# The row one-hots of layer 0's count products, laid out tile by tile instead of twelve tiles interleaved

### What does this kernel compute?

```python
h = jnp.maximum(_layernorm(x, axis=-1), 0.0)
msg = jax.nn.relu(h[src] + edge_attr)
agg = jax.ops.segment_sum(msg, dst, num_segments=N_NODES)
h = (1.0 + eps) * h + agg
x = x + relu(h @ W1 + b1) @ W2 + b2
```

### Which lines change?

The one-hots are stored as (tile, row) instead of (row, tile). The stationary operand of a count product was 128 elements at a step of 12 (24 bytes) and is now 128 elements side by side. The VectorE instruction that fills it has the same 768 elements per partition, but another order: before, its innermost run was six tiles, written to six neighbouring places, with six values of `SLO`; now it is 128 rows, with one value of `SLO` repeated over them. `iota_lo` is laid out to match. Nothing else is changed.

```diff
-        iota_lo = sb("iota_lo", [P, P, HALF], bf16)
+        iota_lo = sb("iota_lo", [P, HALF, P], bf16)
...
-        HOT = narrow(el_flat)[:, 0:2 * SLOT].rearrange("p (two s j) -> p two s j", two=2, j=STILES)
+        HOT = narrow(el_flat)[:, 0:2 * SLOT].rearrange("p (two j s) -> p two j s", two=2, j=STILES)
...
-            nc.gpsimd.iota(iota_lo[:], [[1, P], [0, HALF]], base=0, channel_multiplier=0, allow_small_or_imprecise_dtypes=True).then_inc(s_pre, 1)
+            nc.gpsimd.iota(iota_lo[:], [[0, HALF], [1, P]], base=0, channel_multiplier=0, allow_small_or_imprecise_dtypes=True).then_inc(s_pre, 1)
...
             def row_onehots(at, c, par, j0):
 
                 dve.wait_ge(s_pair, c * PAIRS + (CREDIT - PAIRS))
-                here = SLO[:, bass.ds(at + j0, HALF)].unsqueeze(1).to_broadcast([P, P, HALF])
-                nc.vector.tensor_tensor(HOT[:, par, :, j0:j0 + HALF], iota_lo[:], here, ALU.is_equal).then_inc(s_slo, 1)
+                here = SLO[:, bass.ds(at + j0, HALF)].unsqueeze(2).to_broadcast([P, HALF, P])
+                nc.vector.tensor_tensor(HOT[:, par, j0:j0 + HALF, :], iota_lo[:], here, ALU.is_equal).then_inc(s_slo, 1)
...
-                        rows_here = HOT[:, cc % 2, :, bass.ds(rows_at[2 * pair + w] + k, 1)].rearrange("p s a -> p (s a)")
+                        rows_here = HOT[:, cc % 2, bass.ds(rows_at[2 * pair + w] + k, 1), :].rearrange("p a s -> p (a s)")
```

### What does the profiler show before the change?

How to read it: one execution, slowest core, us unless ns; L and a number is a source line. 1 busy time by engine, 2 the same in 40 slices (tenths; PEclk the granted TensorE clock), 3 DMA queues, 4 the chain that set the end, 5 groups by cost and what they waited for, 6 DMA issues and landing times.

```text
span 3320.9 us, 66534 instructions
## 1 busy us (share of the span) xinstructions
PE 2841.8 (86%) x18215; PEld 2251.7 (68%) x18216; DVE 1934.0 (58%) x3785; ACT 1293.1 (39%) x3028; POOL 2010.7 (61%) x1949
## 2 busy tenths in 40 slices
PE   5898998898999985999968878888888888888888
PEld 2777777777777774898847666666666665666554
DVE  6676777777777755333340466556555555555554
ACT  3444444444444435100053445334333433343313
POOL 3677777777777771777702777565556464646500
PEclk8999989999999987999987899999999999999999
DMA  5455555555545543777704446555555554555534
GB/s 141 129 164 170 162 170 162 162 169 161 172 162 172 163 146 90 199 212 206 202 1 128 131 120 166 144 151 140 147 141 149 143 148 134 155 140 147 143 100 136
DMA packets 510091, 496.06 MB, mean 149 GB/s; under 512 B 50029, under 2 KB 438087, under 8 KB 509831
## 3 DMA queue, kind: packets, MB, share of 16 engines
q1 hardware_dynamic: 431128, 286.66, 30.3%
q0 software_dynamic: 61568, 126.21, 14.6%
q10 hardware_dynamic: 17264, 81.73, 6.2%
HBM read 396.32 MB, written 98.09 MB: 149 GB/s over the span
## 4 chain that ended last, share of the span: by engine, by line
PE 32%; DVE 5%; issue 5%; ACT 3%; DMA 2%; POOL 2%; DVEq 1%; ACTq 0%; SPq 0%; POOLq 0%
PE PS L2725 11%; PE PS L2712 5%; PE PS L2664 5%; PE PS L2667 5%; ACT MSG L1297 2%; PE PS L2675 2%; DVE AD L2131 2%; POOL HT L1007 1%; PE PS L2747 1%; DMA HT<-table,IDX 1%; DVE AD L2097 1%; PE PS L2554 1%; DMA table<-G 0%; DVE MSG L2091 0%; PE PS L2764 0%
## 5 line engine op out<-in xcount | busy, mean ns | idle before, releaser
L942 POOL DMA_INDIRECT G<-table,IDX x832 | 908.9, 1092 | 287.8 <-issue 269.6
L1007 POOL DMA_INDIRECT HT<-table,IDX x624 | 613.5, 983 | 329.9 <-issue 195.0
L2419 PE MATMUL PS<-EL 128*128 128x196 bf16 x3200 | 611.5, 360 | 16.9 <-DVE EL L1841 16.5
L1163 ACT CAST HT<-PS 128x392 bf16<-128x392 f32 x800 | 388.1, 485 | 518.4 <-PE PS L2419 516.3
L2419 PEld LDWEIGHTS PS<-EL 128*128 x3200 | 452.4, 145 | 125.2 <-issue 35.8
L2725 PE MATMUL PS<-H,rels 128*128 128x448 bf16 x1232 | 358.1, 374 | 121.2 <-DVE AD L2131 119.4
L2387 PE MATMUL PS<-OH,MSG 128*128 128x128 f32 x1664 | 362.2, 302 | 105.7 <-ACT MSG L1157 73.2
L1297 ACT ACTIVATE MSG<-PS 128x512 f32<-128x512 f32 x208 | 124.2, 597 | 787.4 <-PE PS L2667 781.6
L1007 POOL DMA_INDIRECT G<-table,IDX x208 | 205.6, 988 | 336.2 <-issue 173.4
L2091 DVE TENSOR_TENSOR MSG<-MSG,PS 128x512 f32<-128x512 f32 x208 | 142.7, 687 | 429.0 <-ACT MSG L1297 423.4
L2387 PEld LDWEIGHTS PS<-OH,MSG 128*128 128x128 f32 x1664 | 287.9, 213 | 145.7 <-issue 73.9
(11 more groups left out here) (279 smaller groups left out, 4706.4 us busy)
## 6 DMA issues: line engine op xcount, KB each, us to landing
counts<-HT ACTq DMA_DIRECT2D x100, 784.0 KB
H<-counts SPq DMA_DIRECT2D x154, 448.0 KB, 4.2
HT<-counts SPq DMA_DIRECT2D x119, 448.0 KB, 3.6
EA<-dst_line SPq DMA_DIRECT2D x208, 256.0 KB
EA<-in_edge_attr_dram SPq DMA_DIRECT2D x207, 256.0 KB
G<-table,IDX POOLq DMA_INDIRECT x1300
EA<-hl_table SPq DMA_DIRECT2D x208, 64.0 KB
HT<-table,IDX POOLq DMA_INDIRECT x624
```

The lines of the kernel that those rows point to most:

```text
L942: nc.gpsimd.indirect_dma_start(G[:, slot, :], None, (table[0], table[2])[n], bass.IndirectOffsetOnAxis(IDX[:, slot:slot + 1], 0)).then_inc ...
L1007: nc.gpsimd.indirect_dma_start(ring(s)[:, k, :], None, table[2], bass.IndirectOffsetOnAxis(IDX[:, at:at + 1], 0)).then_inc(s_gath[s % RING ...
L1163: nc.scalar.copy(STAGE[:, cc % 2, :, pair * 2 * DW:(pair + 1) * 2 * DW].rearrange("p b (w d) -> p b w d", w=2), PS[:, 4 + pair % 4, 0:2 * ...
L2419: last = nc.tensor.matmul(to, rows_here, KEY[:, pair % 4, :, 2 * w + k], start=k == 0, stop=k == 1)
```

### How long did it take before?

| what | value |
|---|---|
| time, median of 3 runs (lowest to highest) | 3314.4 us (3310.19 to 3321.29) |
| the profiled execution's own time, its span | 3322.74 us, 3320.9 us |
| busy over the span: PE, PEld, DVE, ACT, POOL | 86%, 68%, 58%, 39%, 61% |
| row one-hots L1836 on DVE, first and last start | 104.2 us, 1218.5 us |
| row one-hots L1836, min/median/max | 549/590/743 ns |
| count products L2419, first and last start | 110.2 us, 1220.4 us |

### What happened to the run time?

Change in run time: +0.57%.

The change made the kernel slower: 3333.97 us (median of 7 runs, 3328.06 to 3341.06) against 3312.73 us (7 runs), ratio 1.0057, 95% interval 1.0042 to 1.0071. The measured time lies outside the forecast range of 3275 to 3326 us, on the side that was given a chance of 0.17.

The account below looks back on a forecast made before the run. The prediction took GpSimd's gathers and their issue to bound the count stretch. It weighed 20 us gained or lost in gather contention and a longer VectorE loop (3336 us), and named 3306 us without an explicit sum, range 3275 to 3326.

Parts of the forecast that it names:

- the side that was given a chance of 0.17: The forecast's outcome that the whole kernel gets slower by over 0.3%; chance 0.17.
- GpSimd sets the pace and not TensorE: Between about 104 and 1220 us, GpSimd's gathers and issue fill 199.6 of 200 us; TensorE needs 4.96 of 5.56 us per group.
- what TensorE gains from side-by-side weights is worth nothing: In the count stretch, faster weight loads are mostly hidden, and TensorE's gain only becomes waiting for gathers.
- 150 us as the sum if the loads were on the path: 3200 weight loads on TensorE, each 47 ns shorter, from 145 towards 98 ns.
- the fill takes an estimated 950 ns: VectorE's row one-hots, if repeating one value costs the fast rate: 950 instead of 625 ns, 0.33 us more per group.
- VectorE has room: In the count stretch, VectorE's work per group grows from 4.0 to 4.3 us and still fits into 5.56.
- a slower but less greedy fill: Row one-hots on VectorE contend less with GpSimd's gathers, taking away a fifth of their excess: 20 us gained.
- the gathers' excess: On GpSimd, 139 ns per gather of mean over median, 116 us over 832 gathers, likely contention with other engines.
- That second case: The row one-hots hold GpSimd longer, and as much is lost as the other direction gains: 20 us.
- the first: The less greedy row one-hots take a fifth of the contention off GpSimd's gathers: 20 us gained.
- the loop from the accumulator's addition to the next products: VectorE's 0.33 us per group lands on this loop with little slack; a third shows in 200 groups: 3336 us.

### Why was the prediction wrong?

**The main cause.** GpSimd sets the pace of layer 0 by its indirect gathers, and a gather that begins while a VectorE instruction with two SBUF inputs is running ends only 0.82 us behind that instruction's end; left alone it takes 0.94 us. The change made one such instruction, the fill of the row one-hots, longer: 0.96 instead of 0.62 us, 200 times. The gathers held behind it lost 25.3 us instead of 9.4 us, and the first 800 gathers took 1148.6 us instead of 1130.1 us. These 18.5 us are 0.56% of the time of before; the kernel got slower by 0.57%. With the fill as slow as that and in the same place, but with one of its two inputs in PSUM, the kernel was back at the time of before (ratio 1.0000, 0.9985 to 1.0015), and no gather was held behind it. With the fill fast again (556 ns) in the new layout it was back too (0.9993, 0.9980 to 1.0007).

Point by point:

- That GpSimd sets the pace and not TensorE: right. In every kernel tried GpSimd is full, and its first 800 gathers take 992 us of undisturbed gathers and issue, 13 to 19 us of idle time, and the time gathers are held, whether that is 121 or 687 us.
- That what TensorE gains from side-by-side weights is worth nothing: right. Loads went from 145 to 111 ns, products from 180 to 175 ns apart; the new layout with a fast fill gained nothing. The forecast gave 150 us as the sum if the loads were on the path; this was never there: most of a load is hidden, and 5 ns of the 34 show in the step from product to product.
- That the fill takes an estimated 950 ns if repeating one value costs it the fast rate: right, 956 ns. The Trainium skill says in "VectorE: DVE Perf Modes", section "What auto-detection actually checks", that the packed mode wants every tensor in 16 bits with a step of 1 or -1. The trace agrees: an innermost run of one repeated value costs it (956 ns), and a run of two neighbouring copies restores it (556 ns).
- That VectorE has room, 4.3 of 5.56 us per group, so the longer fill still fits: right, and beside the point. VectorE was busy 151 to 157 of 200 us after the change. The room of an engine says whether it becomes the bottleneck, not what it does to the bottleneck.
- That a slower but less greedy fill takes a fifth of the gathers' excess away, a gain of 20 us: this is the step that failed, and it gave the forecast its sign. The forecast saw that gathers took 139 ns more than their shortest, put it down to contention, and named both directions, with 20 us lost if the fill held GpSimd longer. That second case is what happened, with the right size (18.5 us), but the time and the chances went by the first. What holds a gather is an instruction with two SBUF inputs, for as long as it runs, so the slow rate makes it worse: 97 gathers held for over 50 ns instead of 46, up to 0.72 us each instead of 0.39, and the first 800 gathers' excess rose from 125.0 to 142.5 us instead of falling by a fifth. The trace of before had this to show: 200 of its gathers end 0.82 us behind an instruction that fills the key one-hots, as here (its timeline from 600 to 612 us), where the two key one-hots end at 606.90 + 1.89 = 608.79 and the gather at 608.15 + 1.46 = 609.61.

```profile
606.90 1.89 DVE L1841 TENSOR_TENSOR EL<-iota_key,HT 128x1568 bf16<-128x1568 bf16 x2
608.15 1.46 POOL L942 DMA_INDIRECT G<-table,IDX  x1 [0.30 <-issue]
```

- That, on the other side, the loop from the accumulator's addition to the next products gets longer, to 3336 us: the time is nearly the measured 3334 us, but that is luck, the reason is not the one given. With the equally long fill in the same place and one input in PSUM nothing was lost. With the fill moved out of that loop, ahead of the addition, the kernel did not recover; it took 1.0120 times the time of before, because the fill then held gathers for 61.3 us.

**What stays open.** How long gathers are held is not a matter of the instruction's length alone: gathers follow each other every 1.24 us unless one is held, and then all that follow start later, so the place of each VectorE instruction in the sequence counts. A pad of 0.27 us that zeroes PSUM, put behind the fill in the kernel before, made the time 1.0058 times as long and lengthened the gathers by 18.9 us in all. In part of this the pad itself seems to have a hand: 20 gathers, with 10.2 us of held time, began while it ran and ended 0.82 us behind the next instruction. The rest looks like a shift, which no run isolates. A pad of the same length that writes SBUF, ahead of the addition, gave 1.0012 (0.9999 to 1.0025). Two SBUF inputs are not the only thing that holds: at the start of the layer one gather ends 0.82 us behind an instruction with one input, the copy L1723 (0.25 us of held time, in every kernel tried). Nor is it shown what the gather waits for; that the hold vanishes when one input moves to PSUM fits a shared read port.

### What carries over to other kernels?

Where GpSimd issues indirect DMAs without a break, look at the shortest and the mean time of one issue; if they differ, see which VectorE instruction ended a fixed time before each long one, and count every two-input SBUF instruction of VectorE as time that can be taken from GpSimd. The layout that helped TensorE, off the path, was worth nothing here, and by repeating one value along the innermost run it slowed the instruction that fills it (768 bf16 in 956 ns); two copies of the value side by side kept the fast rate (556 ns). Before an instruction is moved or shortened in such a loop, expect the holds to move too, and judge by the sum of held time, not by the one instruction.

### What was not expected of the hardware?

- A held gather ends 0.82 us behind the end of the VectorE instruction that held it, to within about 0.03 us, in all kernels; behind the instruction that wrote bf16 24 bytes apart it was 0.31 us, 0.29 to 0.34.
- 768 bf16 values written one by one at a step of 24 bytes took VectorE 3606 ns (4.7 ns each); written in runs of six at the same step, 625 ns, and side by side with a repeated input, 956 ns.
- With the weights side by side nine in ten products with 196 moving columns at a step of 8 bytes still started 175 ns apart, and the others some 155 ns, although a load takes 111 ns.
- Under a VectorE memset of PSUM, which reads nothing, 20 gathers began that ended only 0.82 us behind the instruction after it, with up to 0.83 us of held time.
